# Own tokens first in the load queue, their statistics in two groups, a split last GELU, and a new order of all queues in a two-layer fp32 kernel

## Chip, cores and metric

The kernel runs on the eight cores of one Trainium2 chip, each core taking 4 of 32 sequences of 256 tokens with 128 channels. The metric is the device time of the slowest core in microseconds (us). Runs of the same kernel show a median and a range; a profile is one more execution of it, with its own time.

## The reference

Two layers are computed on a residual stream `x`. Each layer normalises `x`, then adds an attention branch and a feed-forward branch to it. Cut to what matters:

```
xn = layernorm(x)
x  = x + local_and_latent_attention(xn) + ternary_ffn(xn)       # layer 0
xn = layernorm(x)
x  = x + hyperbolic_attention(xn) + gated_ffn(xn)               # layer 1

# ternary_ffn: mu, var of xn; z = (xn-mu)*rsqrt(var+1e-3)*gamma+beta
#   limit = max(abs(z)) over ALL 32 sequences; clip z, times a ternary weight
# hyperbolic_attention: scores = -arccosh(cosh terms)**2 / sqrt(8), causal softmax, times v
# gated_ffn (widths 128, 512, 512, 512, 128):
#   h = silu(x@w1)*(x@w2); h = gelu(h@h1); h = gelu(h@h2); return h@w3
```

The maximum over all sequences is why every core also loads all 32 sequences (4 chunks of 1 MB) and normalises each token there once more.

## The kernel before

The work is one program per engine, written out by hand as a list of calls: SP (the DMA queue), TensorE (PE), VectorE (DVE), ScalarE (ACT) and GpSimd (POOL). Every engine executes its list strictly in order, and semaphores hold an instruction back until what it reads is there. A call takes a sequence number `s` (0 to 3) and often a unit number `n`; a unit is a tile of 128x1024 values. The four sequences are staggered: layer 1 of sequence 0 runs while layer 0 of sequence 2 is under way. `BANK_USES` says in which order the results of TensorE take turns in each of the five buffers of PSUM, so the order of the calls on TensorE and the order of the tables belong together.

The start. SP loads the constants (`early`, `first`), the core's own tokens `x` (sequence 0, then 1 to 3), the four chunks of all tokens, further weights (`rest`, `near`, `scales`, `first_bf`, `ternary`), and then waits for `write_parts(0, 0)` (L410). DVE takes the statistics of the own tokens (`moments0`, L516, all four sequences in one group), ACT the root (`deviation`, L1430), DVE the reciprocal (`scales`), and DVE or POOL the normalised tokens (`normed`, L528 and L1214). For layer 0 the query and key of a sequence are cut into three bf16 parts (`split`, L1236), which SP writes to DRAM (`write_parts`) and reads back stacked by head (`unstack`, L422) into `q_st` and `k_st`; `window_scores(s, 0)` (L1934) waits for them. Meanwhile DVE and ACT work through the four chunks: `chunk_moments`, `chunk_scales`, `half_normed`, `half_scaled`, `half_most`.

Layer 1 of a sequence: `cosh_scores` on PE (5 units), `clamp_cosh` (L654 on DVE, L1609 on ACT) and `heads_reduced` (L674) per unit, `root` per unit on ACT (two square roots, L1606 and L1607), `minima` (L687) and `minima_root` (L1634) for the 48 row minima, then `sum_cosh`, `log`, `square_log` per unit on ACT, DVE or POOL, `squares_by_key` on PE, `weights1` on ACT, `attend(1, s, v)` on PE. ACT's functions lie in table sets, and `preload_act_table_set` loads one ahead of a stretch that needs it. The feed-forward part is `feed1` (PE, L2189), `tanh` (ACT) and `gate_values` (DVE) for two halves of the hidden layer, `feed2`, `gelu2`, `feed3`, `gelu3` (L1597) and `feed_out` (PE, L2221), then `output` and `store`.

Of the kernel before, what the change touches and what calls it, by code (L numbers as in the profile page):

```python
# [20 lines left out]
ALU = mybir.AluOpType  # L21
# [49 lines left out]
    ],  # L71
# [5 lines left out]
    ],  # L77
# [116 lines left out]
def build(nc, A, out):  # L194
    ctx = ExitStack()
    with ctx:
# [53 lines left out]
        st = sb("st", [P, NB, 6])  # L250
        mean_of = lambda stats, s: stats[:, s].rearrange("p (k c) -> p k c", c=3)[:, :, 1]
# [57 lines left out]

        x_in = [sem("x_in0"), sem("x_in1")]  # L310
# [69 lines left out]
        def _(sp):  # L380
# [77 lines left out]

            load("early")
            load("first")  # L460
            load_x()
# [44 lines left out]
        def _(dve):  # L506
# [2022 lines left out]
```

## Time and profile before

| | us |
|---|---|
| median of 3 runs | 309.31 (308.73 to 310.94) |
| the profiled execution, whole time | 309.75 |
| its span on the slowest core, first to last instruction | 308.0 |
| busy: PE / DVE / ACT / POOL | 239.4 / 231.5 / 214.1 / 131.3 |
| spans of the eight cores | 303.0 to 308.0 |

A row of the timeline reads: start in us, busy us, engine, line, operation, what it writes and reads, how many such instructions, and in brackets how long the engine was idle just before it and what it waited for. SPq are the DMA issues. A share of 1.00 of DMA means that all 16 DMA engines of the core were busy through that stretch. A row of a stretch gives its window, its length, the busy us of PE, PEld (weight loads), DVE, ACT and POOL with their numbers of instructions, PE's granted clock as a share of the full 2.4 GHz, the DMA share and the GB/s.

### The profile page before, as it was taken

The numbers are of one execution on the slowest core, as the hardware profiler recorded it, in microseconds if no ns is written. First come the engines' busy times: TensorE is split into PE (matmuls) and PEld (weight loads), VectorE is DVE, ScalarE is ACT, GpSimd is POOL, SyncE is SP. The second block draws the span as 40 slices with busy tenths as digits, with TensorE's granted clock in tenths as the row PEclk, the third lists the DMA queues.
The fourth block names the chain that finished last, engine by engine and source line by source line (L and its number), as shares of the span: only waits on it lengthen the run. The fifth ranks groups of instructions, "written<-read, shape, count | busy, mean of one in ns | idle before, by whom it ended". The sixth has DMA issues, their size and how long they took to land.

```text
span 308.0 us, 7026 instructions; the slowest of 8 cores (303.0 to 308.0 us)
## 1 busy us (share of the span) xinstructions
PE 239.4 (78%) x2766; PEld 187.9 (61%) x2766; DVE 231.5 (75%) x475; ACT 214.1 (70%) x317; POOL 131.3 (43%) x172
## 2 busy tenths in 40 slices
PE   0042578778869999987699896999983799999985
PEld 0022454645445778765377785787963587889874
DVE  2599997987997578579969874999996935987211
ACT  0239885784324743269688895999998989999901
POOL 2039019549202840447883751864407090325000
PEclk9999975799996999999969997999997879999999
DMA  6999995015610424544100071450000081000000
GB/s 163 310 330 320 243 245 173 2 33 106 157 52 0 101 37 139 138 139 107 36 0 2 2 227 48 141 139 0 2 3 0 7 244 45 2 2 20 2 19 17
DMA packets 33157, 28.91 MB, mean 94 GB/s; under 512 B 1476, under 2 KB 30692, under 8 KB 32484
## 3 DMA queue, kind: packets, MB, share of 16 engines
q1 hardware_dynamic: 33124, 28.46, 33.2%
q8 instruction: 22, 0.36, 0.5%
q14 instruction: 11, 0.09, 0.1%
HBM read 19.48 MB, written 8.91 MB: 92 GB/s over the span
## 4 chain that ended last, share of the span: by engine, by line
PE 48%; DVE 22%; ACT 8%; DMA 8%; issue 6%; POOL 4%; SPq 1%; DVEq 0%; ACTq 0%; POOLq 0%
PE pu L2207 11%; PE pav L2207 7%; DMA k_st<-scr 3%; PE pm L2228 3%; DMA scr<-parts 3%; DVE zmin L685 3%; DMA x<-in_x_own 3%; DVE nmax L705 2%; ACT prob L1548 2%; PE pu L1970 2%; PE pav L2013 2%; PE pu L2013 2%; PE pav L1986 2%; DVE pst L575 2%; DVE zs L908 2%
## 5 line engine op out<-in xcount | busy, mean ns | idle before, releaser
L685 DVE TENSOR_REDUCE zmin<-zc 128x8 f32<-128x1024 f32 (+1 forms) x20 | 23.8, 1212 | 0.3
L1287 POOL TENSOR_TENSOR zs<-zc,zs 128x1024 f32<-128x1024 f32 x7 | 16.6, 2367 | 16.6 <-ACT zc L1607 16.6
L2207 PE MATMUL pu<-hid,h1t 128*128 128x256 f32 x96 | 22.7, 383 | 0.5 <-DVEq L926 0.4
L1606 ACT ACTIVATE zs<-zc 128x1024 f32<-128x1024 f32 x20 | 20.9, 1046 | 0.1
L705 DVE TENSOR_REDUCE nmax<-pu 128x4 f32<-128x768 f32 (+1 forms) x18 | 17.5, 993 | 4.6 <-PE pu L1902 4.6
L1292 POOL TENSOR_TENSOR zs<-zs 128x1024 f32<-128x1024 f32 x7 | 14.2, 2046 | 15.6 <-ACT zs L1649 15.6
L1607 ACT ACTIVATE zc<-zc 128x1024 f32<-128x1024 f32 x20 | 20.8, 1042 | 0.0
L1649 ACT ACTIVATE zs<-zs 128x1024 f32<-128x1024 f32 x20 | 20.5, 1045 | 0.0
L1548 ACT ACTIVATE prob<-pu 128x1024 f32<-128x1024 f32 x17 | 16.9, 1026 | 4.5 <-PE pu L1970 4.5
L2207 PEld LDWEIGHTS pu<-hid,h1t 128*128 128x128 f32 x96 | 17.5, 190 | 3.5 <-DVEq L926 0.7
L2054 PE MATMUL pm<-pack_early,xn 128*128 128x128 f32 x16 | 3.8, 325 | 18.8 <-POOL xf L1226 16.7
L1260 POOL TENSOR_SCALAR_AFFINE_SELECT prob<-prob 128x1024 f32<-128x1024 f32 x8 | 8.7, 1091 | 19.9 <-ACT prob L1548 19.9
L908 DVE TENSOR_TENSOR zs<-zs 128x1024 f32<-128x1024 f32 x10 | 12.9, 1297 | 4.4 <-ACT zs L1649 4.4
L913 DVE TENSOR_TENSOR zs<-zc,zs 128x1024 f32<-128x1024 f32 x13 | 15.9, 1244 | 0.0
L1986 PE MATMUL pu<-pack_early,zs 128*128 128x128 f32 x96 | 14.8, 276 | 1.0 <-DVE nmax L705 0.5
L2207 PE MATMUL pav<-hid,h2t 128*128 128x256 f32 x64 | 15.3, 387 | 0.0
L2207 PE MATMUL pu<-hid,h2t 128*128 128x256 f32 x64 | 15.1, 384 | 0.0
L2013 PE MATMUL pu<-prob,v_st 128*32 128x64 f32 (+2 forms) x512 | 14.4, 267 | 0.8 <-ACTq L1664 0.8
L1265 POOL TENSOR_TENSOR rs<-ve,mhalf 128x2 f32<-128x2 f32 x4 | 3.8, 950 | 25.4 <-DVE ve L836 25.4
L1254 POOL TENSOR_SCALAR_AFFINE_SELECT prob<-prob 128x512 f32<-128x512 f32 x16 | 10.8, 672 | 8.9 <-ACT prob L1548 8.9
L2054 PEld LDWEIGHTS pm<-pack_early,xn 128*128 128x128 f32 x16 | 1.8, 157 | 19.8 <-issue 18.9
L2013 PEld LDWEIGHTS pu<-prob,v_st 128*32 128x32 f32 x512 | 11.0, 110 | 4.4 <-issue 2.3
(313 smaller groups left out, 762.7 us busy)
## 6 DMA issues: line engine op xcount, KB each, us to landing
scr<-parts SPq DMA_DIRECT2D x16, 192.0 KB, 2.6
scr<-parts SPq DMA_DIRECT2D x8, 384.0 KB, 3.3
zc<-in_x_all SPq DMA_DIRECT2D x2, 1024.0 KB, 13.2
zs<-in_x_all SPq DMA_DIRECT2D x2, 1024.0 KB, 16.2
scr<-parts SPq DMA_DIRECT2D x16, 128.0 KB, 3.1
q_st<-scr SPq DMA_DIRECT2D x8, 256.0 KB, 5.0
k_st<-scr SPq DMA_DIRECT2D x8, 256.0 KB, 5.7
q_st<-scr SPq DMA_DIRECT2D x4, 512.0 KB, 4.9
```

What stands on the lines that cost most here:

```text
L685: V.tensor_reduce(out=dst, in_=src, axis=AX_X, op=ALU.min).then_inc(min_taken.sem, 1)
L705: V.tensor_reduce(out=dst, in_=src, axis=AX_X, op=ALU.max, negate=True).then_inc(u.free, 1)
L908: V.tensor_tensor(zs[:, c], zs[:, c], zs[:, c], ALU.mult).then_inc(sq_done[s][n], 1)
L913: V.tensor_tensor(zs[:, c], zc[:, c], zs[:, c], ALU.add).then_inc(sum_done[n], 1)
L1287: G.tensor_tensor(zs[:, c], zc[:, c], zs[:, c], ALU.add).then_inc(sum_done[n], 1)
L1548: S.activation(prob0[:, n * UNIT:(n + 1) * UNIT], u.ap, ACT.Exp, scale=SCALE).then_inc(u.free, 1)
L1606: S.activation(low, z, ACT.Sqrt, bias=(MIN_COSH - 1.0) / 2, scale=0.5)
L1607: return S.activation(high, z, ACT.Sqrt, bias=(MIN_COSH + 1.0) / 2, scale=0.5)
L1649: S.activation(zs[:, c], zs[:, c], ACT.Ln).then_inc(ln_done.sem, 1)
L1986: PE.matmul(u.ap[:, o + p * P:o + (p + 1) * P], zs[:, n * UNIT + o + p * P:n * UNIT + o + (p + 1) * P], ident[:], start=(p == 0), stop=Fal ...
L2013: return PE.matmul(u.ap[32 * g:32 * g + 32, v * BANK + queries.start:v * BANK + queries.stop], strip(k, h), src, start=first, stop=final)
L2207: last = PE.matmul(u.ap[:, c * T:(c + 1) * T], w[:, k, c * P:(c + 1) * P], src[:, k, :], start=(k == 0), stop=(k == HC - 1))
```

## The change

**Own tokens first.** `load_x` is cut in two, and both loads of the own tokens now stand at the head of the DMA queue; `ternary` comes up to fourth place; `scales`, `rest` and `first_bf` go behind `write_parts(0, 0)`.

**Statistics in two groups.** `moments0`, `deviation`, `scales`, `variance_again` and `deviation_again` run once for sequence 0 and once for 1 to 3. `normed(0)` and `normed(2)` move from DVE to POOL.

**The last second GELU in halves.** For sequence 3 `gelu3` and `feed_out` become `gelu3_halves` and `feed_out_halves`.

**A new order.** The lists of all five engines and the five bank tables are rewritten. Some calls change engine: `clamp_cosh(0, 1)` and `clamp_cosh(1, 1)` go from ACT to DVE, `split` and a few `sum_cosh` and `square_log` swap between DVE and POOL. ACT has one table load more (25 instead of 24).

The core of the diff:

```diff
+        GROUPS = (range(0, 1), range(1, NB))
+        rows_of = lambda g: slice(GROUPS[g][0], GROUPS[g][-1] + 1)
+        group_of = lambda s: 0 if s in GROUPS[0] else 1
...
+            load_x0()
+            load_x()
             load("early")
+            load_ternary()
             load("first")
-            load_x()
             load_chunk(0)
             load_chunk(1)
             load_chunk(2)
             load_chunk(3)
+            load("near")
+            write_parts(0, 0)
+            load_scales()
             load("rest")
-            load("near")
-            load_scales()
-            load("first_bf")
-            load_ternary()
-            write_parts(0, 0)
             load_deep(1)
             unstack(0, 0)
             shift_ones()
+            load("first_bf")
             load_deep(0)
...
-            def moments0():
+            def moments0(g):
+                dve.wait_ge(x_in[g], 16)
+                for s in GROUPS[g]:
                     last = V.bn_stats(st[:, s], x[:, s].rearrange("p k d -> p d k"))
                 own(last)
...
+            def gelu3_halves(s):
+                use("yffn", s - 1).wait_full(act)
+                u = use("f3", s)
+                act.wait_ge(f3_half, 1)
+                S.activation(hid3[:, 0:2].rearrange("p c t -> p (c t)"), u.ap[:, 0:BANK], ACT.Gelu).then_inc(hid3_half, 1)
+                u.wait_full(act)
+                S.activation(hid3[:, 2:4].rearrange("p c t -> p (c t)"), u.ap[:, BANK:2 * BANK], ACT.Gelu).then_inc(u.free, 1)
...
             minima_root(1)
+            S.preload_act_table_set(EXP_TANH)
+            gate_exp(3)
             S.preload_act_table_set(GELU)
             gelu3(1)
             S.preload_act_table_set(LOG_EXP)
-            gate_exp(3)
             minima_log(1)
...
             S.preload_act_table_set(EXP_TANH)
+            tanh(3, "f1_2")
             weights1(2, 0)
-            tanh(3, "f1_2")
             S.preload_act_table_set(LOG_EXP)
             log(2, 4)
...
+            def feed_out_halves(s):
+                u = use("yffn", s)
+                pe.wait_ge(hid3_half, 1)
+                u.wait_free(pe)
+                for half in range(2):
+                    if half:
+                        use("f3", s).wait_drained(pe)
+                    for k in range(BLK):
+                        c = slice(k * P, (k + 1) * P)
+                        for n in range(2 * half, 2 * half + 2):
+                            last = PE.matmul(u.ap[:, c], hid3[:, n, c], w3t[:, n, :], start=(k == 0 and n == 0), stop=(k == BLK - 1 and n == HC - 1))
+                last.then_inc(u.full, 1)
```

Three places of the new order follow. A row gives the line, the operation, what it writes and reads, and its shape.

The DMA queue (SP) at the start, before: from `rest` to the first stacked keys (`scr` is the copy in DRAM, `parts` its source, `zc<-in_scales` is `scales`, `h2t` is `load_deep(1)`).

```order
L382 DMA pack_rest<-in_rest 128x1026
L382 DMA pack_near<-in_near 128x1665
L390 DMA zc<-in_scales 128x2048
L382 DMA pack_first_bf<-in_first_bf 128x768
L386 DMA zs<-in_ternary 128x256
L416 DMA scr<-parts 128x3x256 x2
L416 DMA scr<-parts 128x2x256
L418 DMA scr<-parts 128x2x768
L420 DMA scr<-parts 128x512
L394 DMA h2t<-in_h2t 128x4x512
```

The same stretch now, from `near` on.

```order
L385 DMA pack_near<-in_near 128x1665
L420 DMA scr<-parts 128x3x256 x2
L420 DMA scr<-parts 128x2x256
L422 DMA scr<-parts 128x2x768
L424 DMA scr<-parts 128x512
L393 DMA zc<-in_scales 128x2048
L385 DMA pack_rest<-in_rest 128x1026
L397 DMA h2t<-in_h2t 128x4x512
L447 DMA q_st<-scr 64x8x256 x2
L447 DMA k_st<-scr 64x8x256 x2
L412 DMA k_st<-in_shift_ones 2x8x256 x2
```

`scales` and `rest` now stand behind the five writes of `write_parts(0, 0)` and ahead of the reads of `q_st` and `k_st`; before, they were ahead of both.

ACT in layer 1 of sequence 0, before: from `latent_weights_t(3)` (`prob_l<-pm`) on the roots of units 2 to 4 (`zs<-zc`, `zc<-zc`), with the small `minima_root(0)` (`zsr`, `zsq`) between them, up to the load of the log table.

```order
L1625 ACTIVATE prob_l<-pm 128x512
L1606 ACTIVATE zs<-zc 128x1024
L1607 ACTIVATE zc<-zc 128x1024
L1606 ACTIVATE zsr<-zmin 128x48
L1607 ACTIVATE zsq<-zmin 128x48
L1606 ACTIVATE zs<-zc 128x1024
L1607 ACTIVATE zc<-zc 128x1024
L1606 ACTIVATE zs<-zc 128x1024
L1607 ACTIVATE zc<-zc 128x1024
L1756 ACT_TABLE_LOAD
```

The same stretch now, from unit 2.

```order
L1623 ACTIVATE zs<-zc 128x1024
L1624 ACTIVATE zc<-zc 128x1024
L1623 ACTIVATE zs<-zc 128x1024
L1624 ACTIVATE zc<-zc 128x1024
L1623 ACTIVATE zs<-zc 128x1024
L1624 ACTIVATE zc<-zc 128x1024
L1623 ACTIVATE zsr<-zmin 128x48
L1624 ACTIVATE zsq<-zmin 128x48
L1775 ACT_TABLE_LOAD
```

`minima_root(0)` has moved behind the last root, so the roots of units 3 and 4 no longer stand behind the wait for the minima.

PE in layer 1 of sequences 1 and 3, before: the last `squares_by_key(1, 4)` rows (L1986, L1993), then at once the second half of `feed1(3)` (L2199, L2200), `maxima_t(1, 2)` and `embedded_t(3)`.

```order
L1986 MATMUL pav<-pack_early,zs 128x128 x4
L1993 MATMUL pav<-m_t,pack_rest_bf 128x128 x4
L2199 MATMUL pu<-xn_t,pack_near 128x256
L2200 MATMUL pu<-xn_t,pack_near 128x256
L2199 MATMUL pu<-xn_t,pack_near 128x256
L2200 MATMUL pu<-xn_t,pack_near 128x256
L2073 MATMUL pm<-pack_early,nmax 16x128 x3
L2054 MATMUL pm<-pack_early,emb 128x128 x4
```

Now (line numbers are 18 higher, `feed_out(1)` is L2249).

```order
L2004 MATMUL pu<-pack_early,zs 128x128 x4
L2011 MATMUL pu<-m_t,pack_rest_bf 128x128 x4
L2249 MATMUL pm<-pack_rest,hid 128x128 x8
L2072 MATMUL pm<-pack_early,emb 128x128 x4
L2031 MATMUL pav<-prob,v_st 32x128 x4
```

`feed_out(1)` has taken the place of the second half of `feed1(3)`, which now follows `attend(1, 1, 1)`.

## Rows read from the trace of the kernel before

**Rows 1.** Spans of the cores (us, mean granted clock), and the page's chain by engine.

```profile
core 0: 308.0 us, clock 0.934
...
PE 48%; DVE 22%; ACT 8%; DMA 8%; issue 6%; POOL 4%; SPq 1%; DVEq 0%; ACTq 0%; POOLq 0%
```

**Rows 2.** Three stretches of layer 1, busy time of each engine.

```profile
156.00:168.00 12.00, 11.27 (x86) 8.70 (x86) 9.59 (x20) 10.20 (x20) 7.86 (x13) 0.85 0.00 0
...
216.00:228.00 12.00, 12.00 (x129) 10.74 (x128) 11.45 (x15) 11.49 (x14) 2.98 (x3) 1.00 0.01 2
228.00:240.00 12.00, 6.24 (x30) 4.42 (x28) 8.87 (x20) 11.11 (x20) 5.62 (x12) 0.78 0.01 1
```

**Rows 3.** Timeline of the last 14 us, PE and ACT.

```profile
302.14 1.02 ACT L1602 ACTIVATE hid<-pu 128x1024 f32<-128x1024 f32 x1 [1.35 <-PE pu L2207]
...
303.22 2.05 PE L2228 MATMUL pm<-pack_rest,hid 128*128 128x128 f32 x16 [0.73 <-ACT hid L1602]
```

**Rows 4.** The chain that ended last, its start: start us, us, what.

```profile
2.18 7.96 DMA x<-in_x_own
...
27.92 8.04 DMA scr<-parts
```

**Rows 5.** DMA of the start: what, KB each, us from issue to landing.

```profile
pack_early<-in_early SPq DMA_DIRECT2D x1, 326.0 KB, 3.6
...
zs<-in_ternary SPq DMA_DIRECT2D x1, 128.0 KB, 24.2
...
h1t<-in_h1t SPq DMA_DIRECT2D x1, 1024.0 KB, 9.6
```

**Rows 6.** Three stretches of the start, the same view as the second group.

```profile
2.00:26.00 24.00, 3.16 (x8) 1.89 (x8) 15.89 (x60) 7.53 (x20) 6.40 (x12) 1.00 0.98 294
...
32.00:36.00 4.00, 2.50 (x22) 1.94 (x21) 3.93 (x12) 3.11 (x3) 0.00 (x0) 1.00 1.10 174
36.00:46.00 10.00, 5.96 (x28) 4.33 (x26) 9.87 (x24) 8.85 (x17) 0.85 (x1) 0.83 1.00 263
```

**Rows 7.** Timeline of the start: the first issues of L416, and PE's wait.

```profile
26.72 1.84 SPq L416 DMA_DIRECT2D scr<-parts  x3
...
47.69 0.61 PE L1947 MATMUL pav<-k_st,q_st 64*128 64x128 bf16 x8 [2.80 <-DMA k_st<-scr]
```

**Rows 8.** Timeline of 127 to 158 us: PE, DVE, ACT.

```profile
127.25 1.89 PE L2207 MATMUL pu<-hid,h2t 128*128 128x256 f32 x8
133.62 0.42 PE L1917 MATMUL pu<-k_st,q_st 64*64 64x128 bf16 x16
...
132.53 0.69 DVE L923 TENSOR_TENSOR hid<-pav,hid 128x512 f32<-128x512 f32 x1
134.19 1.23 DVE L667 TENSOR_SCALAR zc<-pu 128x1024 f32<-128x1024 f32 x1 [0.60 <-PE pu L1917]
148.72 1.22 DVE L685 TENSOR_REDUCE zmin<-zc 128x16 f32<-128x1024 f32 x1
...
142.35 1.28 ACT L1748 ACT_TABLE_LOAD   x1
143.65 1.06 ACT L1606 ACTIVATE zs<-zc 128x1024 f32<-128x1024 f32 x1
152.48 0.24 ACT L1606 ACTIVATE zsr<-zmin 128x48 f32<-128x48 f32 x1 [2.56 <-DVE zmin L691]
156.66 1.28 ACT L1756 ACT_TABLE_LOAD   x1
```

**Rows 9.** Timeline of PE from 223 to 250 us.

```profile
223.61 0.59 PE L2199 MATMUL pu<-xn_t,pack_near 128*128 128x256 f32 x2
...
235.79 1.19 PE L2199 MATMUL pu<-xn_t,pack_near 128*128 128x256 f32 x2 [5.76 <-DVE hid L923]
...
238.49 1.06 PE L2200 MATMUL pu<-xn_t,pack_near 128*128 128x256 f32 x2
...
247.10 2.62 PE L2228 MATMUL pm<-pack_rest,hid 128*128 128x128 f32 x16 [2.01 <-DVE m_t L774]
```

More of the change, by code:

```diff
@@ L484, in _ @@
             unstack(0, 2)
+            load("rest_bf")
             write_parts(1, 0)
@@ L1140, in _ @@
             minkowski(3)
+            clamp_cosh(2, 4)
+            heads_reduced(2, 4)
+            gate_values(3, "f1_0")
+            minima(2)
+            sum_cosh(2, 0)
+            sum_cosh(2, 3)
             sum_cosh(2, 1)
-            sum_cosh(2, 0)
-            gate_values(3, "f1_0")
             embedding(3)
@@ L1729, in _ @@
             norm_exps(0)
+            latent_copied(2)
             gate_exp(1)
@@ L1780, in _ @@
             S.preload_act_table_set(EXP_TANH)
+            weights1(0, 1)
+            tanh(2, "f1_0")
             importance_exp(2)
             weights1(0, 4)
-            tanh(2, "f1_0")
             tanh(2, "f1_2")
@@ L2209, in feed @@
                     last.then_inc(u.full, 1)
+                return last
             def feed2(s, c):
@@ L2218, in feed3 @@
                     use("f2", s).wait_drained(pe)
-                feed(use("f3", s), h2t, hid2, c)
+                last = feed(use("f3", s), h2t, hid2, c)
+                if s == NB - 1 and c == 1:
+                    last.then_inc(f3_half, 1)
             def feed_out(s):
@@ L2320, in _ @@
             embedded_t(0)
-            window_scores(2, 0)
             feed2(0, 2)
@@ L2324, in _ @@
             feed2(0, 3)
+            window_scores(2, 0)
+            window_scores(2, 1)
             layer0_out(1)
-            window_scores(2, 1)
+            feed3(0, 0)
             window_scores(2, 3)
-            feed3(0, 0)
+            window_scores(2, 4)
             feed3(0, 1)
             window_scores(2, 2)
-            window_scores(2, 4)
-            feed3(0, 2)
             window_scores(2, 5)
             normed1_t(1)
+            feed3(0, 2)
+            maxima_t(0, 2)
             feed3(0, 3)
-            maxima_t(0, 2)
+            cosh_scores(0, 0)
+            project1(1, 0)
+            project1(1, 1)
             feed1(1, "f1_0")
-            latent_project(2)
-            feed1(1, "f1_2")
-            cosh_scores(0, 0)
-            cosh_scores(0, 1)
-            project1(1, 1)
-            project1(1, 0)
-            scores_by_key(2, 5)
-            scores_by_key(2, 2)
-            project_values0(2)
-            scores_by_key(2, 4)
-            scores_by_key(2, 1)
-            scores_by_key(2, 0)
-            scores_by_key(2, 3)
-            cosh_scores(0, 3)
-            latent_weights_t(3)
-            cosh_scores(0, 4)
+            feed1(1, "f1_2")
+            scores_by_key(2, 5)
+            scores_by_key(2, 1)
+            latent_weights_t(3)
+            cosh_scores(0, 1)
+            scores_by_key(2, 2)
+            scores_by_key(2, 0)
+            scores_by_key(2, 4)
+            scores_by_key(2, 3)
+            project_values0(2)
+            cosh_scores(0, 4)
+            cosh_scores(0, 3)
+            latent_project(2)
             cosh_scores(0, 2)
@@ L2387, in _ @@
             scores_by_key(3, 5)
-            scores_by_key(3, 0)
+            scores_by_key(3, 4)
             attended_t(1, 0)
             embedded_t(2)
+            scores_by_key(3, 0)
+            scores_by_key(3, 3)
+            cosh_scores(1, 0)
+            cosh_scores(1, 1)
+            scores_by_key(3, 1)
             y1_t(0)
-            scores_by_key(3, 1)
-            scores_by_key(3, 4)
-            scores_by_key(3, 3)
             latent_project(3)
-            project_out(0)
-            cosh_scores(1, 0)
             scores_by_key(3, 2)
             cosh_scores(1, 4)
-            cosh_scores(1, 1)
-            feed_out(0)
+            feed3(1, 0)
+            cosh_scores(1, 2)
             cosh_scores(1, 3)
-            cosh_scores(1, 2)
+            project_out(0)
+            feed3(1, 1)
             attend(0, 3, 0)
             attend(0, 3, 1)
-            feed3(1, 0)
-            feed3(1, 1)
+            feed_out(0)
+            attended_t(0, 3)
             feed3(1, 2)
-            attended_t(0, 3)
             cosh_scores(2, 0)
-            cosh_scores(2, 2)
+            cosh_scores(2, 1)
             feed3(1, 3)
@@ L2414, in _ @@
             feed2(2, 1)
+            cosh_scores(2, 2)
             cosh_scores(2, 3)
-            cosh_scores(2, 1)
             maxima_t(1, 1)
@@ L2446, in _ @@
             cosh_scores(3, 1)
+            cosh_scores(3, 2)
+            cosh_scores(3, 4)
             project_out(1)
-            feed3(2, 0)
-            cosh_scores(3, 2)
             cosh_scores(3, 3)
-            feed3(2, 1)
             feed2(3, 0)
-            cosh_scores(3, 4)
             feed2(3, 1)
             feed2(3, 2)
+            feed3(2, 0)
+            feed3(2, 1)
+            feed3(2, 2)
+            feed3(2, 3)
             attend(1, 2, 0)
-            feed3(2, 2)
-            feed2(3, 3)
             attend(1, 2, 1)
             maxima_t(1, 3)
-            feed3(2, 3)
+            feed2(3, 3)
             squares_by_key(3, 0)
@@ L2473, in _ @@
             feed3(3, 0)
+            feed3(3, 1)
             attended_t(1, 3)
-            feed3(3, 1)
             feed3(3, 2)
@@ L2479, in _ @@
             project_out(3)
-            feed_out(3)
+            feed_out_halves(3)
 def kernel(**inputs):
```

520 lines of the change are left out of this document (260 added, 260 removed), and 33 rows, old and new, of the table BANK_USES.

## The prediction

> **What bounds the kernel now.** I first read the spans of the cores: core 0 is the slowest at 308.0 us, at a mean granted clock of 0.934 of 2.4 GHz [rows 1]. The page's chain of the work that ended last says who holds the end up: PE 48% and DVE 22% of the span, ACT 8%, DMA 8% [rows 1]. An average over stages hides where that is, so I cut the span into stretches. Through most of layer 1 two or three engines are full at once: PE 11.27 of 12 us from 156 on, PE 12.00, DVE 11.45 and ACT 11.49 of 12 from 216 on [rows 2]. In such a stretch moving a call gives little, because each engine has other work standing behind it. Four places are different. At the start the DMA engines are the full resource (share 0.98 to 1.10 from 2 to 46 us) while PE has 3.16 us of work in 24 [rows 6]. Near 130 to 157 ACT waits for DVE, and DVE for PE [rows 8]. From 228 to 240 PE is busy for only 6.24 of 12 us [rows 2]. At the end nothing is left to lie beside a wait [rows 3]. The prediction prices the change at these places, against the profiled execution's own 309.75 us, which is 0.44 above the median of 309.31.
>
> **The end.** PE's last `feed_out(3)` waited 0.73 us for the second GELU of 1.02 [rows 3]. With halves, the first half of `feed_out` starts on the first half of the GELU, which itself starts when half of `feed3` is done. The second half of the GELU costs at least half of 1.02 and less than all of it; it lies beside the first half of `feed_out`, 2.05/2 = 1.03 us [rows 3]. So the wait goes and nothing takes its place: -0.73, the upper bound of the gain; the lower is 0, if the halves' hand-over costs what it saves.
>
> **The start.** The chain begins with the own tokens: they land 7.96 us after their issue, at 10.14 [rows 4]. `early`, the first in the queue, took 3.6 us from issue to landing [rows 5], so tokens that stand first land about 4.4 after the start, at most 5.7 us sooner. All of it would reach the writes of the parts, issued at 26.72, and after them `k_st`, for which PE waited 2.80 us before its matmuls at 47.69 [rows 7]. But the DMA engines have no gap to let it through. Before, 8.45 MB of loads ended with `ternary`, issued at 7.78 and landed 24.2 us later, near 32.0 [rows 5]: 0.28 MB per us from 2 us on. Now 6.68 MB stand ahead of the writes and end near 2 + 6.68/0.28 = 25.8, then come the writes (1.05 MB) and `scales`, `rest` and `h2t` (2.62 MB), and only then the reads of `q_st` and `k_st` (1.05 MB). Except for `first_bf` (0.2 MB), which now comes behind them, these are the bytes that stood ahead of `k_st` before. I therefore take 0 for the start. Its bounds are -2.8, PE's whole wait for `k_st`, and +0.7, `first_bf` at 263 GB/s behind `k_st` [rows 6]. The second group of statistics adds some ten small instructions on DVE, ACT and POOL; DVE is busy 15.89 of 24 us and ACT 7.53 of 24 there [rows 6], and a few of about 0.2 us each (the shortest in the rows shown is 0.24 [rows 8]) lie in the gaps. Priced at nothing; without that cover, 10 x 0.24 = 2.4 us over three engines.
>
> **127 to 157.** Before, `cosh_scores(0, 0)` stood behind two halves of `feed1`: it ran at 133.62, though the matmuls ahead of those halves ended at 127.25 + 1.89 = 129.14 [rows 8]. DVE's clamp waited for it until 134.19, which is 0.57 after its start. Now it stands directly behind `feed3(0, 3)`; the clamp could begin at 129.14 + 0.57 = 129.7, and I take 130.3 for the small calls ahead of it. From 134.19 to the end of the last reduction at 148.72 + 1.22 = 149.94 DVE needed 15.75 us [rows 8]. Now it has also `clamp_cosh(0, 1)` (1.23), the gate of another half (two of 0.69) and three small calls (0.6): 130.3 + 15.75 + 3.2 = 149.2. Two reductions earlier, at 149.2 - 2.4 = 146.8, the root of unit 2 may begin on ACT. A root is two instructions, 1.9 us when they follow each other (1.06 with the next one starting 0.96 after it) [rows 8], and three end at 152.5. The small root of the minima then adds 0.4, and the table of the logarithms is loaded at 152.9 instead of 156.66: -3.7. Before, ACT waited 2.56 us for the minima with two roots queued behind it [rows 8]; that wait goes, since `minima_root(0)` now comes last. PE has 11.27 of 12 us of work in the stretch behind [rows 2], so not all of it arrives; I take two thirds, -2.5, between 0 and -3.7.
>
> **ACT from 192 on.** It is full (11.49 and 11.11 of 12 [rows 2]), so what is added there counts. `clamp_cosh(1, 1)` leaves it, -1.02 by the row of an equal width [rows 3]; one more table load comes, +1.28 [rows 8]. Sum +0.26, bounds 0 and +1.28. What a switch of tables costs is seen at 142.35: the load took 1.28, and the next activation began 0.02 us after its end [rows 8].
>
> The Trainium skill's page "ScalarE: Activation LUTs", section "What ACT_TABLE_LOAD costs", puts a switch at 1.28 us for the load and 1.38 for a drain, 2.66 together. The load agrees with this trace; by the page's drain the sum would be 1.38 higher, and the trace shows no such time behind the load.
>
> **229 to 257.** PE waited 5.76 us before the second half of `feed1(3)` at 235.79, and `feed_out(1)`, 2.62 us, ran only at 247.10, behind `attend` and on the path [rows 9]. Now `feed_out(1)` runs in that wait and the half of `feed1` goes behind `attend(1, 1)`. That half took 3.76 us here (235.79 to 238.49 + 1.06) at a clock that had fallen (mean 0.78 of 228 to 240 [rows 2]), and 1.9 at full clock (223.61 with the next three 0.43 apart) [rows 9]. So the path loses 2.62 and takes in 1.9: -0.7, or with the slow clock 3.76 - 2.62 = +1.1. The tanh of that half now goes ahead of a 1024 wide `weights1` (1.02 [rows 3]); half of it counts, -0.5. Together -1.2, from -1.7 to +1.1.
>
> Every other place of the new order I take as 0 with 2 us either way, an estimate: two thirds of the wait that the one at 235.79 shows would already be more.
>
> **The sum.** -0.73 + 0 - 2.5 + 0.26 - 1.2 = -4.2, from 309.75 to 305.6, and against the median 305.1. The terms miss independently, so I add the distances to their bounds as squares: downward 2.8, 1.2, 0.3, 0.5 and 2 make 3.7, upward 0.7, 0.7, 2.5, 1.0, 2.3 and 2 make 4.2. The forecast's own range is 301.4 to 309.3.
>
> **The rivals.** *Waits only move.* PE, DVE and ACT are full together from 216 on [rows 2]; what ACT gains at 157 then becomes its wait for PE, and only the end and the extra load count: 309.31 - 0.73 + 0.26 = 308.8. For it speak the full stretches [rows 2], against it PE's idle time ahead of 235.79 [rows 9].
>
> *The start passes whole.* If the writes find their way past the loads that stand behind them, `k_st` lands 5.7 us sooner and, with all other terms, the time is 305.1 - 5.7 = 299.4. For it: the chain does begin with the tokens [rows 4]. Against it: DMA has no idle share until 46 us [rows 6], and PE waited only 2.80 for `k_st` [rows 7].
>
> *Slower: `scales`, `rest` and `h2t` hold `k_st` up.* They are issued between the writes and the reads. If writes, loads and small reads mix as from 32 to 36, at 174 GB/s [rows 6], then 3.67 MB after 25.8 take 21.1 us, to 46.9, and the reads with `first_bf` (1.25 MB at 263 GB/s) 4.7 more: 51.6. If `h1t` (1.05 MB, [rows 5]) shares with them, it is 55.8, or 8.1 later than 47.69, and the time is 305.1 + 8.1 = 313.2. It decides from a start of PE's matmuls at 51.9, where it eats the 4.2 of the sum.
>
> The Trainium skill's page "DMA: Bandwidth & Descriptors", section "Queues, rings and completion order", has each DMA engine take descriptors in the order of its ring, which would put the reads behind all of those loads, as in this rival. The trace agrees as far as `ternary` goes: 128 KB, issued last, landed 24.2 us later [rows 5].
>
> **How the numbers follow.** The forecast 0.50; waits only move 0.20; the start passes whole 0.11; slower by `k_st` 0.16; another way 0.03. The range 300.5 to 311 holds the forecast, the second case and parts of the two outer ones, and leaves out about 2 in 10. One per cent is about what a measurement of this kernel can tell from no change: below 306.2 is faster, above 312.4 slower. Faster are three quarters of the forecast (0.38) and the whole start (0.11): 0.49. Slower is most of the last rival: 0.13. The rest, 0.38, lies within 1%.
>
> **What would show it.** In the changed profile: PE's first `window_scores` near 47.7, with the DMA share still at 1 until 46 us (near 42 the start has passed, beyond 51.9 the slow rival holds); the load of the log table in layer 1 of sequence 0 near 153; no wait of 0.7 before the last `feed_out`; `feed_out(1)` before 240 and a wait of PE shorter than 5.76 there. The prediction is wrong if an engine now waits at a place that this list does not have: above all ACT at `gate_exp(3)`, which is now called earlier and holds everything behind it on ACT until the gate's logits are there.

## The result, and the profile after

The changed kernel takes 312.72 us (309.86 to 314.33, 19 runs), the kernel before 309.35 us (308.54 to 311.18, 19 runs, same chip). The ratio of the means is 1.0086, 95% interval 1.0064 to 1.0109: slower by 2.7 us (the medians lie 3.4 apart). The forecast was 305.1, and 312.7 lies beyond the upper end of its range, 311.0.

The spans of two cores of the changed kernel and their mean granted clock, against [rows 1]:

```profile
core 0: 310.1 us, clock 0.933
...
core 7: 311.8 us, clock 0.945
```

And the page's chain by engine:

```profile
PE 30%; ACT 24%; DVE 21%; issue 10%; DMA 8%; SPq 4%; POOL 1%; DVEq 0%; ACTq 0%; POOLq 0%
```

The clock is about what it was. So is the busy time of PE (238.9 us) and of ACT (213.8), while that of DVE has risen from 231.5 to 239.3. ACT's share of the chain has risen from 8 to 24%. The stretches of [rows 2] and the first of [rows 6] say where to look (core 7, as in all rows of the changed kernel):

```profile
2.00:26.00 24.00, 4.81 (x16) 3.46 (x16) 17.25 (x66) 10.76 (x25) 9.43 (x13) 1.00 0.98 295
156.00:168.00 12.00, 6.96 (x46) 3.85 (x45) 11.86 (x12) 6.30 (x16) 5.93 (x4) 0.89 0.00 0
...
228.00:240.00 12.00, 6.57 (x70) 5.43 (x69) 11.65 (x19) 11.88 (x13) 4.70 (x13) 0.88 0.01 3
```

From 156 to 168 PE has fallen from 11.27 busy us to 6.96, ACT from 10.20 to 6.30. DVE seems full (11.86), yet with 12 instructions where it had 20 in 9.59 us. An engine that is busier with fewer instructions has larger ones or is held up in them; the rows decide. Timeline of that stretch, DVE and POOL, then PE and ACT:

```profile
153.85 0.22 DVE L693 TENSOR_TENSOR zmin<-zmin 64x16 f32<-64x16 f32 x1
155.19 2.42 DVE L808 TENSOR_TENSOR glog<-glog,remote 128x32 f32<-128x32 f32 x1
160.79 0.35 DVE L824 RECIPROCAL gate<-gexp 128x32 f32<-128x32 f32 x1
161.18 1.65 DVE L826 TENSOR_TENSOR gr<-gr,gate 128x256 f32<-128x256 f32 x1
162.86 2.44 DVE L827 TENSOR_TENSOR gr<-gr,remote 128x256 f32<-128x256 f32 x1
...
154.97 2.34 POOL L1294 TENSOR_TENSOR zs<-zc,zs 128x1024 f32<-128x1024 f32 x1
160.65 1.89 POOL L1299 TENSOR_TENSOR zs<-zs 128x1024 f32<-128x1024 f32 x1 [3.10 <-ACT zs L1666]
162.51 2.52 POOL L1294 TENSOR_TENSOR zs<-zc,zs 128x1024 f32<-128x1024 f32 x1
...
165.36 0.69 PE L2072 MATMUL pm<-pack_early,gr 128*128 128x128 f32 x2 [3.04 <-DVE gr L827]
...
156.69 1.28 ACT L1775 ACT_TABLE_LOAD   x1
166.15 0.38 ACT L1504 ACTIVATE out_t<-pm 128x256 f32<-128x256 f32 x1 [5.57 <-PE pm L2072]
```

Three small DVE instructions, the last one of `gate_logits(2)` and two of `mix(2)` (the gate and mix of sequence 2), take 2.42, 1.65 and 2.44 us. Each lies beside a `sum_cosh` (L1294) or `square_log` (L1299) on POOL, and each ends just behind it: at 157.61, 162.83 and 165.30, where the POOL rows end at 157.31, 162.54 and 165.03. The two of `mix(2)` are as long on all eight cores (1.62 to 2.06, and 2.44 or 2.45 us); in the kernel before both take 0.42 or 0.43 on all eight. PE then waits 3.04 us for `gr`, and ACT 5.57 for PE, with the logarithms queued behind `out_t`.

For the whole kernel the next table gives the time between milestones: each is the start of the first row of that call in a core's timeline, and the number is the mean over the eight cores of one profiled execution (us). The last row ends with DVE's last `output`, ahead of the last store. The last column is the best version, told below.

| from, to | before | changed | e_pool |
|---|---|---|---|
| start, first `window_scores` (PE) | 46.21 | 47.64 | 46.38 |
| to `gelu2(0)` (ACT) | 70.39 | 72.47 | 72.69 |
| to `minima_root(0)` | 33.83 | 34.12 | 34.11 |
| to `log(0, 0)` | 6.38 | 3.23 | 3.23 |
| to `mixed_copied(2)` (`out_t`) | 5.55 | 6.58 | 3.27 |
| to `root(1, 0)` | 34.18 | 35.98 | 34.48 |
| to `gelu2(2)` | 25.64 | 26.86 | 26.72 |
| to ACT's copy `o_t` of layer 1, sequence 1 | 22.16 | 21.09 | 21.09 |
| to the last `out_t` (sequence 3) | 53.47 | 53.67 | 53.70 |
| to the end of the last `output` (DVE) | 5.39 | 5.30 | 5.31 |

Some rows differ from one execution to the next. The first is 46.16 to 47.64 in the eight kernels below that start as the changed one does. The row to `root(1, 0)` is 34.49 to 34.99 in the four that keep the changed kernel's calls there (e_fbf, e_tab, e_own, e_loads), so only 0.3 to 0.8 of its 1.80 above the kernel before is seen again.

The start. Timeline of SP and PE, against [rows 7]:

```profile
22.57 1.53 SPq L420 DMA_DIRECT2D scr<-parts  x3
...
33.11 6.86 SPq L447 DMA_DIRECT2D k_st<-scr  x2
...
41.56 1.81 SPq L385 DMA_DIRECT2D pack_first_bf<-in_first_bf  x1
...
48.56 0.61 PE L1965 MATMUL pu<-k_st,q_st 64*128 64x128 bf16 x8 [5.54 <-DMA pack_first_bf<-in_first_bf]
```

The writes leave 4.15 us sooner than before (26.72 to 22.57), and PE begins 0.87 later (47.69 to 48.56). SP itself stood 6.86 us on the two reads of `k_st` (4.12 to 6.86 on the eight cores).

### The profile page after: what moved, and what is told of

Same layout as the page of the kernel before. It is cut to its first block, busy times and chain, and to the rows that moved or that the text cites. A ratio compares the mean times of both kernels' runs of the same rounds, so it can differ in the third digit from the quotient of the medians.

```text
span 311.8 us, 7037 instructions; the slowest of 8 cores (307.0 to 311.8 us)
## 1 busy us (share of the span) xinstructions
PE 238.9 (77%) x2766; PEld 187.7 (60%) x2766; DVE 239.3 (77%) x478; ACT 213.8 (69%) x319; POOL 135.7 (44%) x178
## 4 chain that ended last, share of the span: by engine, by line
PE 30%; ACT 24%; DVE 21%; issue 10%; DMA 8%; SPq 4%; POOL 1%; DVEq 0%; ACTq 0%; POOLq 0%
PE pu L2225 7%; DMA zc<-in_x_all 4%; ACT prob L1678 3%; ACT zs L1666 3%; ACT zs L1623 3%; SPq L447 3%; ACT zc L1624 3%; DMA scr<-parts 2%; DVE nmax L708 2%; DMA pack_first_bf<-in_first_bf 2%; PE pav L2225 2%; PE pav L2031 2%; ACT prob L1557 2%; PE pm L2072 2%; DVE zs L608 1%
## 5 line engine op out<-in xcount | busy, mean ns | idle before, releaser
L1294 POOL TENSOR_TENSOR zs<-zc,zs 128x1024 f32<-128x1024 f32 x8 | 19.1, 2391 | 18.5 <-ACT zc L1624 18.5
L2004 PE MATMUL pu<-pack_early,zs 128*128 128x128 f32 x104 | 16.9, 287 | 6.5 <-DVE hid L926 5.4
L2004 PEld LDWEIGHTS pu<-pack_early,zs 128*128 128x128 f32 x104 | 11.8, 147 | 8.0 <-issue 5.9
L2031 PE MATMUL pav<-prob,v_st 128*32 128x64 f32 (+2 forms) x544 | 12.7, 242 | 4.9 <-issue 3.9
L1557 ACT ACTIVATE prob<-pu 128x1024 f32<-128x1024 f32 x15 | 15.0, 1024 | 1.7 <-PE pu L1988 1.5
L1299 POOL TENSOR_TENSOR zs<-zs 128x1024 f32<-128x1024 f32 x6 | 11.4, 1900 | 10.8 <-ACT zs L1666 10.8
L2031 PEld LDWEIGHTS pav<-prob,v_st 128*32 128x32 f32 x544 | 10.5, 110 | 7.2 <-issue 6.4
L1272 POOL TENSOR_TENSOR rs<-ve,mhalf 128x2 f32<-128x2 f32 x4 | 2.9, 722 | 26.7 <-DVE ve L839 26.7
L916 DVE TENSOR_TENSOR zs<-zc,zs 128x1024 f32<-128x1024 f32 x12 | 14.2, 1212 | 0.0
L1678 ACT ACTIVATE prob<-pu 128x1024 f32<-128x1024 f32 x13 | 13.1, 1020 | 0.6 <-PE pu L2011 0.5
```

What stands on the lines that cost most here:

```text
L916: V.tensor_tensor(zs[:, c], zc[:, c], zs[:, c], ALU.add).then_inc(sum_done[n], 1)
L1294: G.tensor_tensor(zs[:, c], zc[:, c], zs[:, c], ALU.add).then_inc(sum_done[n], 1)
L1557: S.activation(prob0[:, n * UNIT:(n + 1) * UNIT], u.ap, ACT.Exp, scale=SCALE).then_inc(u.free, 1)
L1678: S.activation(prob0[:, n * UNIT:(n + 1) * UNIT], u.ap, ACT.Exp, scale=-4.0 * SCALE).then_inc(u.free, 1)
L2004: PE.matmul(u.ap[:, o + p * P:o + (p + 1) * P], zs[:, n * UNIT + o + p * P:n * UNIT + o + (p + 1) * P], ident[:], start=(p == 0), stop=Fal ...
L2031: return PE.matmul(u.ap[32 * g:32 * g + 32, v * BANK + queries.start:v * BANK + queries.stop], strip(k, h), src, start=first, stop=final)
```

## The experiments

Two theories. **Theory 1:** the new order puts POOL's `square_log(0, 0)` and `sum_cosh(0, 4)` beside DVE's `mix(2)`, each holds a DVE instruction for its own length, and with them PE and ACT. **Theory 2:** the time lies elsewhere: in the start, in ACT's extra table load, or in ACT's order. The diffs are those of the call lists, against the changed kernel unless another is named; each ratio is to the kernel before on the same chip.

**e_pool: take the two calls off POOL.** `square_log(0, 2)` goes to POOL in exchange.

```diff
 # POOL
-square_log(0, 0)
-sum_cosh(0, 4)
+square_log(0, 2)
 # ACT, behind latent_copied(3)
-square_log(0, 2)
+square_log(0, 0)
 # DVE, behind sum_cosh(0, 3)
+sum_cosh(0, 4)
```

> The changed kernel with sum_cosh(0, 4) on VectorE behind sum_cosh(0, 3), and the units of square_log swapped: unit 0 on ScalarE, unit 2 on GpSimd, so that GpSimd has no work of its own between 158 and 165 us. Theory 1 (VectorE is held up beside GpSimd, and ScalarE's logarithms are queued behind): the two instructions of mix(2), 1.65 and 2.44 us in the changed kernel, fall to about 0.43 each, out_t of sequence 2 comes about 3 us earlier, and the time against the kernel before falls from 1.0086 to between 0.999 and 1.003. Theory 2 (the wait is one of the order as a whole, and goes elsewhere): the two instructions shorten, but the time stays within 0.5 us of the changed kernel, 1.007 to 1.010.

Measured: 306.9 us, ratio 0.9956 (0.9933 to 0.9978). Timeline of core 5, DVE, POOL and ACT:

```profile
154.82 2.75 DVE L693 TENSOR_TENSOR zmin<-zmin 64x16 f32<-64x16 f32 x1
162.26 0.42 DVE L826 TENSOR_TENSOR gr<-gr,gate 128x256 f32<-128x256 f32 x1
162.72 0.42 DVE L827 TENSOR_TENSOR gr<-gr,remote 128x256 f32<-128x256 f32 x1
...
155.17 2.36 POOL L1295 TENSOR_TENSOR zs<-zc,zs 128x1024 f32<-128x1024 f32 x1
...
165.35 0.38 ACT L1504 ACTIVATE out_t<-pm 128x256 f32<-128x256 f32 x1 [3.28 <-PE pm L2072]
```

Both instructions are back at 0.42. From `log(0, 0)` to `out_t` the mean falls from 6.58 to 3.27: 3.31 us, where 1.65 + 2.44 - 2 x 0.42 = 3.25 were to come free. The gap of the two ratios, 0.013, is 4.0 us of 309 (each ratio is uncertain by 0.7 us), more than Theory 1 had asked. The one POOL call left beside this stretch, `sum_cosh(0, 2)`, on this core holds another DVE instruction up, the minima (L693, 2.75 us instead of 0.22); on the other seven it still holds `glog` (2.42 or 2.43).

**e_sum4: half of it.** Only `sum_cosh(0, 4)` leaves POOL.

```diff
 # POOL, behind square_log(0, 0)
-sum_cosh(0, 4)
 # DVE, behind sum_cosh(0, 3)
+sum_cosh(0, 4)
```

> The changed kernel with sum_cosh(0, 4) moved from GpSimd to VectorE, behind sum_cosh(0, 3); square_log(0, 0) stays on GpSimd. It takes away one of the two stretches of GpSimd's work that lie beside mix(2). Theory 1 (VectorE is held until GpSimd's instruction ends, each time): the second instruction of mix(2) falls from 2.44 to 0.43 us, the first stays near 1.65, and the time lies between that of the changed kernel and that with both taken away, about 1.000 to 1.003 against the kernel before. Theory 2 (what counts in the earlier run is that logarithm and square of units 0 and 2 changed engines, not the hold-up): the time stays at 1.007 or above.

Measured: 309.89 us, ratio 1.0016 (0.9980 to 1.0051). Timeline of DVE and POOL on core 4:

```profile
159.27 1.61 DVE L826 TENSOR_TENSOR gr<-gr,gate 128x256 f32<-128x256 f32 x1
160.92 0.42 DVE L827 TENSOR_TENSOR gr<-gr,remote 128x256 f32<-128x256 f32 x1
...
158.70 1.90 POOL L1300 TENSOR_TENSOR zs<-zs 128x1024 f32<-128x1024 f32 x1 [3.05 <-ACT zs L1666]
```

The instruction beside the call that stayed is still held, the other is free: the hold-up goes call by call.

**e_pool2: the third call as well.** Against e_pool.

```diff
 # POOL, behind values1(0)
-sum_cosh(0, 2)
 # DVE, ahead of sum_cosh(0, 3)
+sum_cosh(0, 2)
```

> As e_pool, with sum_cosh(0,2) taken off POOL too and put on DVE behind mix(2). Theory 1 (an instruction on POOL holds short DVE instructions up): DVE's minima (2.75 us in e_pool, beside POOL's sum_cosh(0,2)) falls to about 0.2, ACT's log table load comes about 2 us sooner, ratio to before 0.989 to 0.995. Theory 2 (behind the minima PE or DVE is the next bound, and DVE has 1.2 us more to do): the minima shortens, but the stretch to mixed_copied(2) as a whole does not; ratio 0.995 to 0.999.

Measured: 308.07 us, ratio 0.9979 (0.9949 to 1.0009). Timeline of core 5:

```profile
151.86 0.22 DVE L693 TENSOR_TENSOR zmin<-zmin 64x16 f32<-64x16 f32 x1
153.20 0.19 DVE L808 TENSOR_TENSOR glog<-glog,remote 128x32 f32<-128x32 f32 x1
157.76 3.49 DVE L916 TENSOR_TENSOR zs<-zc,zs 128x1024 f32<-128x1024 f32 x3
...
158.50 0.36 ACT L1504 ACTIVATE out_t<-pm 128x256 f32<-128x256 f32 x1
...
162.17 0.36 PE L1972 MATMUL pu<-k_st,q_st 64*64 64x192 bf16 x8 [1.77 <-DVE nmax L708]
```

Every small instruction is short now, and ACT no longer waits for `out_t`: the stretch from `log(0, 0)` to it falls to 1.03. But the next one, to `root(1, 0)`, grows from 34.48 to 37.04, and nothing is won over the two. DVE has three sums (3.49) to do ahead of `window_maxima`, and PE waits 1.77 us for those; that this is the reason was not tried apart. The ratio is Theory 2's, though not its wording: the stretch to `mixed_copied(2)` did get shorter, and the next one took the gain.

**e_logs: ACT's order.** The logarithms no longer stand behind the wait for `out_t`.

```diff
 # ACT, behind log(0, 0)
-mixed_copied(2)
 log(0, 1)
 log(0, 2)
+mixed_copied(2)
```

> The changed kernel with one call moved on ScalarE: the copy for layer0_out(2) (mixed_copied(2)) behind log(0, 2) instead of ahead of log(0, 1). VectorE and GpSimd are as in the changed kernel. Theory 1 (mix(2) on VectorE is late, and with it everything behind layer0_out(2)): the logarithms fill ScalarE's wait of 5.6 us, but the hold-up of VectorE grows or stays, and the time falls by 1 us at most, 1.005 to 1.009. Theory 2 (it is ScalarE's order that costs the time: two logarithms queued behind out_t): the time falls by 2 to 3 us, 0.999 to 1.002.

Measured: 313.39 us, ratio 1.0124 (1.0046 to 1.0202). No gain: Theory 2's range lies outside the interval, and the stretch stays at 6.53. ACT's order passes the wait on, it doesn't make it.

**e_fbf: `first_bf` early.**

```diff
 # SP
 load("near")
+load("first_bf")
 write_parts(0, 0)
...
 shift_ones()
-load("first_bf")
```

> The changed kernel with first_bf loaded right behind near, ahead of write_parts(0, 0). Theory 1 (the start is late because first_bf lands behind k_st): the first window_scores moves from about 48.5 to 47 or earlier, and most of that reaches the end: about 1 us, 1.004 to 1.006 against the kernel before. Theory 2 (k_st itself lands as late, 12 us after its issue, since 2.6 MB stand in front of it): the wait is then put down to k_st, the start gains 0.5 us at most, and the time stays at 1.007 to 1.010.

Measured: 311.54 us, ratio 1.0085 (1.0066 to 1.0105), as the changed kernel. PE's first `window_scores` comes at 46.64 as the mean of the cores, where the eight kernels that start as the changed one does have 46.63 on average. The timeline of core 5 shows that the wait has only gone over to the last piece of `k_st`, which is queued behind the same bytes.

```profile
46.98 0.61 PE L1965 MATMUL pu<-k_st,q_st 64*128 64x128 bf16 x8 [2.34 <-DMA k_st<-in_shift_ones]
```

**e_loads and p_loads: the whole load order of before**, in the changed kernel and in e_pool.

```diff
 # SP
-load_x0()
-load_x()
 load("early")
-load_ternary()
 load("first")
+load_x0()
+load_x()
 load_chunk(0)
...
+load("rest")
 load("near")
+load_scales()
+load("first_bf")
+load_ternary()
 write_parts(0, 0)
-load_scales()
-load("rest")
...
-load("first_bf")
```

> The changed kernel with the constants, the own tokens, the chunks and all later loads in the order of before (first_bf ahead of the writes again). Theory 1 (the start decides nothing, DMA is full until 46 us under either order): first window_scores between 46.5 and 48.5 as the mean of the cores, ratio to before 1.006 to 1.011, as the changed kernel. Theory 2 (the new load order itself costs the start 1 us or more): first window_scores near 46.2 and ratio 1.002 to 1.006. If the tokens at the head had gained something: first window_scores later than 48.5, ratio above 1.011.

> e_pool with the loads in the order of before. Theory 1 (the load order decides nothing): ratio to before 0.994 to 0.999, as e_pool. Theory 2 (the new load order costs 1 us or more that arrives at the end): 0.989 to 0.994.

Measured: 330.84 us, ratio 1.0714 (1.0658 to 1.0770), and 327.15 us, ratio 1.0575 (1.0515 to 1.0634). Neither theory had this. Timeline of DVE in e_loads, core 5:

```profile
30.43 0.28 DVE L569 TENSOR_REDUCE wcol<-zs 128x1 f32<-128x128 f32 x1 [17.16 <-DMA zs<-in_ternary]
```

The new list of DVE reads `ternary` ahead of all chunk statistics, and `ternary` came last again. PE's first `window_scores` came at 64.89 (e_loads) and 64.55 (p_loads) instead of 47.64. So the two runs say nothing on the own tokens; they show that load order and DVE's list are one piece.

**e_own: only the own tokens go back**, behind `early`, `ternary` and `first`.

```diff
 # SP
-load_x0()
-load_x()
 load("early")
 load_ternary()
 load("first")
+load_x0()
+load_x()
```

> The changed kernel with the two loads of the own tokens behind early, ternary and first instead of at the head; all else as changed. Theory 1 (the tokens at the head gain nothing at the end of the start, since DMA is full until PE's window_scores): DVE's first statistics begin near 7 us instead of 3.1, the writes of the parts are issued up to 3 us later (22.6 before this edit, in the changed kernel), but the first window_scores as the mean of the cores stays between 46.5 and 48.5, ratio to before 1.005 to 1.012. Theory 2 (the new list of DVE needs its tokens early, because the statistics stand ahead of the chunks): first window_scores 49 to 51, ratio 1.013 to 1.02. If the tokens at the head cost something: below 46.5 and below 1.005.

Measured: 316.85 us, ratio 1.0202 (1.0070 to 1.0334). The first `window_scores` comes at 50.70 as the mean of the cores, 3.06 later than in the changed kernel's profile and 4.1 later than the 46.63 that the eight kernels with its start have on average. In the timeline of core 3 the writes leave 4.33 later than on core 7 there (22.57):

```profile
26.90 1.48 SPq L420 DMA_DIRECT2D scr<-parts  x3
```

The interval of the ratio is wide and reaches into the ranges of both theories; the start decides for Theory 2 (49 to 51): with this list of DVE the tokens at the head do carry through, although DMA is full.

**e_tab: without the extra table load.** `gate_exp(3)` stands again behind the log table's load.

```diff
 # ACT, behind minima_root(1)
-S.preload_act_table_set(EXP_TANH)
-gate_exp(3)
 S.preload_act_table_set(GELU)
 gelu3(1)
 S.preload_act_table_set(LOG_EXP)
+gate_exp(3)
```

> The changed kernel without the extra table load: gate_exp(3) stands behind gelu3(1) and the load of the log table, as in the kernel before. Theory 1 (ScalarE is full from 192 us on, so the load counts in full): minima_log(1) comes 1.3 us earlier and the time falls by 1 to 1.5 us, 1.004 to 1.006 against the kernel before. Theory 2 (the earlier gate_exp(3) pays for its load, since mix(3) is waited for): no change or slower, 1.008 to 1.012.

Measured: 312.75 us, ratio 1.0127 (1.0106 to 1.0148): slower still. From `root(1, 0)` to `gelu2(2)` it takes 29.05 instead of 26.86: with its 1.28 us of load, the earlier gate makes the stretch 2.2 shorter. Without it DVE waits 1.28 us for the gate's exponent, and behind that ACT 1.22 for DVE and 1.38 for PE (core 7).

**b_cosh: the gain of 127 to 157 alone, on the kernel before.**

```diff
 # PE
+cosh_scores(0, 0)
 feed1(1, "f1_0")
 latent_project(2)
 feed1(1, "f1_2")
-cosh_scores(0, 0)
 # DVE
+clamp_cosh(0, 0)
 gate_values(1, "f1_0")
 remote_bias(2)
-clamp_cosh(0, 0)
 # ACT
 root(0, 2)
-minima_root(0)
 root(0, 3)
 root(0, 4)
+minima_root(0)
```

> The kernel before with one piece of the new order alone: cosh_scores(0, 0) ahead of both halves of feed1(1), its clamp ahead of gate_values(1), and minima_root(0) behind the last root. Theory 1 (as predicted): the log table of sequence 0 is loaded 2.5 to 3.7 us earlier and two thirds of that reach the end: 0.992 against the kernel before. Theory 2 (what is won at 157 us is lost to the next wait, ScalarE behind out_t of sequence 2 and VectorE beside GpSimd): the load comes earlier, but the time stays at 0.997 to 1.003.

Measured: 308.71 us, ratio 1.0017 (0.9991 to 1.0042): nothing. In ACT's timeline of core 4 the roots run without a gap, and then the gate's logits are late, a wait that this core does not have in the kernel before:

```profile
153.11 1.28 ACT L1756 ACT_TABLE_LOAD   x1
155.90 0.23 ACT L1552 ACTIVATE gexp<-glog 128x32 f32<-128x32 f32 x1 [1.51 <-DVE glog L805]
```

**c_yffn and c_early: two more tries on e_pool.** c_yffn gives the last `feed_out` (`yffn` of sequence 3) the other buffer of PSUM; c_early calls ACT's `values_shifted(0)` and `latent_weights(3)` sooner.

```diff
 # c_yffn, BANK_USES
-misc0: ... (3, "y1"), (3, "yffn")
+misc0: ... (3, "y1")
-misc1: ... (2, "yffn")
+misc1: ... (2, "yffn"), (3, "yffn")
 # c_early, ACT, behind latent_copied(2)
+values_shifted(0)
+latent_weights(3)
 gate_exp(1)
 operands1(0)
 mixed_copied(1)
-values_shifted(0)
-latent_weights(3)
```

> The kernel with both stretches of GpSimd's work taken away, and with the result of feed_out(3) in the other small PSUM buffer (at the end of misc1 instead of misc0), so that it no longer waits for attention_out(3) to have read y1 of sequence 3. Theory 1 (the gain of the GELU in halves, predicted at 0.73 us and seen as 0.08, was kept back by that buffer): the wait of about 0.7 us ahead of the last feed_out goes, the stretch from the last out_t to the end falls from 5.30 to about 4.65 us, and the time against the kernel before is about 0.002 below that of the run without this edit (0.9956). Theory 2 (the second half of the GELU sets the end anyway): 5.2 to 5.3 us, no change.

> The kernel with both stretches of GpSimd's work taken away, and with latent_weights(3) and values_shifted(0) called on ScalarE ahead of gate_exp(1), where ScalarE waits 4 to 6 us, instead of directly ahead of the load of the GELU table. Theory 1 (these two calls are 0.9 of the 2.2 us that the changed kernel loses between the first window_scores and gelu2(0)): gelu2(0) comes about 0.9 us earlier, and some of it reaches the end, 0.993 to 0.995 against the kernel before. Theory 2 (PE is full there and sets the pace): gelu2(0) moves, the time stays at 0.9956 within 0.001.

Measured: 308.84 us, ratio 0.9979 (0.9950 to 1.0009), and 308.18 us, ratio 0.9971 (0.9940 to 1.0002). Neither is better than e_pool. In c_yffn the last `feed_out` waits longer than the 0.68 of the changed kernel, now for `output(2)`, which holds the other buffer (PE, core 0):

```profile
294.32 2.02 PE L2262 MATMUL pm<-pack_rest,hid 128*128 128x128 f32 x16 [1.01 <-DVE x L954]
```

In c_early the way to `gelu2(0)` falls from 72.69 to 71.26, but 0.80 of that is lost by `minima_root(0)` (34.91 instead of 34.11), and the rest does not show in the time. The fall itself proves little: e_pool2, which leaves the two calls where they were, has 71.39.

## Why the prediction was wrong

**The step that failed: "every other place of the new order I take as 0 with 2 us either way".** It read the lists of PE, ACT, DVE and SP, and never laid POOL's list beside DVE's. Two POOL calls that now stand beside `mix(2)` cost 4.0 us by e_pool's ratio and 3.3 by the stretch to `out_t`, which is about the whole gain that was forecast. The sign of the result hangs on this term: with those calls elsewhere the same new order is faster than before (0.9956). It is not the whole miss: 0.9956 is 307.9 us, still 2.8 above the forecast. The hold-up was even in the trace of before, in the middle of the stretch that was priced. Timeline of the kernel before, DVE and POOL:

```profile
150.28 1.99 DVE L690 TENSOR_TENSOR zmin<-zmin 64x16 f32<-64x16 f32 x1
152.28 0.17 DVE L691 TENSOR_TENSOR zmin<-zmin 64x16 f32<-64x16 f32 x1
...
149.90 2.33 POOL L1287 TENSOR_TENSOR zs<-zc,zs 128x1024 f32<-128x1024 f32 x1
```

A 64x16 minimum took 1.99 us and the like one behind it 0.17. Of the 2.56 us that ACT waited for the minima [rows 8], 1.8 were this. The prediction took that wait as one of order and did not ask why its releaser was slow.

The same step missed 48 to 118 us, where the way to `gelu2(0)` grew by 2.1 (70.39 to 72.47; 71.39 to 73.10 in the ten others with this order there). The trace shows the same kind of hold-up there. Timeline of the changed kernel, DVE and POOL:

```profile
70.97 1.14 DVE L730 TENSOR_TENSOR pack_first<-rk_t,pack_first 32x256 f32<-32x256 f32 x1
...
105.09 1.13 DVE L873 TENSOR_TENSOR emb<-u_qk 128x512 f32<-128x512 f32 x1
...
107.47 0.98 DVE L877 TENSOR_SCALAR mink<-mink 128x64 f32<-128x64 f32 x1
...
70.76 1.09 POOL L1267 TENSOR_SCALAR_AFFINE_SELECT prob<-prob 128x1024 f32<-128x1024 f32 x1
...
105.05 0.64 POOL L1263 TENSOR_SCALAR_AFFINE_SELECT prob<-prob 128x512 f32<-128x512 f32 x1
...
107.27 1.13 POOL L1267 TENSOR_SCALAR_AFFINE_SELECT prob<-prob 128x1024 f32<-128x1024 f32 x1
```

The same three calls take 0.46, 0.68 and 0.20 on core 0 of the kernel before, and they are longer now on all eight cores. As the mean of the cores they are 1.9 us longer together, close to the 2.1. No run takes these POOL calls away, so that they are the cause is not shown.

**The start, 0 between -2.8 and +0.7.** As a net it about stands: +1.43 in this execution, beyond its bound, but +0.17 in e_pool and +0.42 as the mean of the eight kernels here with the changed load order and nothing changed ahead of it (46.16 to 47.64). The kernel before moves as much: b_cosh, which starts as it does, has 45.62 where its own profile has 46.21. The reason given was only half right. The gain of the writes that leave 4.15 us sooner was gone when PE began, with the DMA engines full (share 0.98 from 2 to 26 us), but e_own shows that the tokens at the head are worth 3 to 4 us within the new order. So a gain of the tokens and a loss of about that size in the rest of the new order cancel; that the net is near 0 is partly luck.

**The rival with `k_st` held up** did not decide: PE began at 48.56, well short of the 51.9 from which it would. Something was held there (6.86 us on SP's queue), but not for the 8.1 that it reckoned with (its 55.8 comes to 55.6 by the rates that it names). That the whole start passes is refuted by the same row. That its 313.2 lies near the 312.7 measured is coincidence. **Waits only move** (308.8) had the kind of loss right, as the gain at 157 was lost behind it; but it expected ACT to wait for a full PE, where PE itself waited for DVE, and it has no term that makes the kernel slower.

**127 to 157, -2.5.** The gain came: from `gelu2(0)` to `log(0, 0)` 37.35 instead of 40.21, -2.9, and the roots run without a gap. What failed is what stands behind it. The prediction let a third get lost to a full PE; in fact PE fell to 6.96 of 12 us there and waited for DVE, and the stretches to `root(1, 0)` lost 1.03 + 1.80 = 2.8 in this execution, all that was won (1.3 to 1.8 with the 34.49 to 34.99 of the other kernels). The log table's load stands at 156.69 on core 7, not near 153, because that core comes to `gelu2(0)` only at 122.49, 3.8 later than core 0 before. b_cosh shows that the gain doesn't pass alone in the old order either, where the gate's logits come late.

**ACT from 192 on, +0.26.** The stretch to `gelu2(2)` rose by 1.22, near the upper bound of 1.28. e_tab shows that the extra load is not to blame: without it the stretch is 2.2 longer still. ACT was not held at `gate_exp(3)`, the place that the prediction feared most.

**229 to 257, -1.2.** The size came out, -1.07 by the table, but not by the way described. The timeline of PE against [rows 9]:

```profile
238.95 1.08 PE L2004 MATMUL pu<-pack_early,zs 128*128 128x128 f32 x4 [5.43 <-DVE hid L926]
...
241.53 3.12 PE L2249 MATMUL pm<-pack_rest,hid 128*128 128x128 f32 x16
```

`feed_out(1)` runs at 241.53 instead of 247.10. It does not fill the wait, which is still 5.43, and so it began after 240. In its new place it runs ahead of `attend(1, 1)`, and the second half of `feed1(3)` has left that way; which of the moves gave the 1.07 was not tried apart, so the close number is in part luck.

**The end, -0.73.** It gave -0.09. "The wait goes and nothing takes its place" failed in its second half. Timeline of the last us, ACT, PE and DVE, against [rows 3]:

```profile
304.49 0.59 ACT L1617 ACTIVATE hid<-pu 128x512 f32<-128x512 f32 x1
305.88 0.60 ACT L1619 ACTIVATE hid<-pu 128x512 f32<-128x512 f32 x1 [0.80 <-PE pu L2225]
...
306.96 2.02 PE L2262 MATMUL pm<-pack_rest,hid 128*128 128x128 f32 x16 [0.68 <-DVE x L948]
...
306.39 0.42 DVE L948 TENSOR_TENSOR x<-pm,x 128x256 f32<-128x256 f32 x1 [2.90 <-PE pm L2275]
```

The first half was ready at 305.08, but the buffer of PSUM into which `feed_out` writes was free only when DVE had read `y1` of sequence 3 from it (L948). The bank tables say so: `yffn` of sequence 3 stands right behind that `y1`, in the kernel before too. There DVE read it until 303.02, 0.20 ahead of `feed_out` at 303.22 [rows 3], so no more than 0.2 of the 0.73 was to be had (DVE before):

```profile
302.60 0.42 DVE L945 TENSOR_TENSOR x<-pm,x 128x256 f32<-128x256 f32 x1 [4.29 <-PE pm L2241]
```

c_yffn found the other buffer no freer.

## What to carry to other kernels

When a change moves calls on GpSimd or VectorE, lay the two lists beside each other: each large POOL operation is a time in which a short DVE instruction on tensors in SBUF, with two inputs above all, may stand still, and what waits for it too. Look for such instructions by their mean time against the same line elsewhere, since busy time counts the standing as work. When a wait is planned away, ask what releases the same instruction next (its PSUM buffer, its other operand), and treat a load order and the list of the engine that reads the loads as one thing.

## What the runs showed of the hardware

A short DVE instruction that meets a large POOL operation, such as a 128x1024 TENSOR_TENSOR, can be held until that has ended. In the changed kernel three took 2.42, 1.65 and 2.44 us where the same lines in e_pool2 take 0.19 and, in e_pool, 0.42, and their ends lay 0.27 to 0.30 us behind the POOL row's. In e_pool the minima began at 154.82, ahead of the `sum_cosh` at 155.17 and under POOL's smaller copies, and still ended only behind it. Not all are held: the reciprocal at 160.79 took its 0.35 in the middle of such a POOL row. Those held beside `mix(2)` are additions, a product and minima with two tensor inputs, in SBUF (`glog` and `remote`, `gr` and `gate`, two parts of `zmin`). L877 above, with one tensor input, took 0.98 instead of 0.20, so two inputs are not the only case.

The Trainium skill, page "SBUF — State Buffer", section "SBUF: two separate sides", says that VectorE and GpSimd share one pair of ports under an exclusive lock: a VectorE operation in a two-port performance mode, or one with two SBUF inputs beside a GpSimd operation that reads SBUF, and the GpSimd operation exclude each other for a whole instruction, and the later one blocks. The traces agree, by the three rows above and by the reciprocal, which has one input; in which mode L877 ran, no run here shows. By this rule the new POOL list was a place to price before the change ran.

Beside that, the SP queue itself can stand: the issue of the two reads of `k_st` took 6.86 us where it took 1.31 in the kernel before (4.12 to 6.86 against 1.24 to 1.36 on the eight cores). What it waited for was not tried.
